# A graph layer with residual and layer norm: sixteen units of four batch rows in place of groups of two, and the diagonal term taken out of the matrix sum

## The diff under test

A unit is now four batch rows with one of the two nodes of each partition: again sixteen units of 128x512 elements. One float32 product per row multiplies by both [W[0] - W[1], W[1]] (256 columns); its first half goes out of PSUM as `hd`, scaled by the diagonal in the copy on ACT (for the first four units by POOL afterwards), and is added to x + bias on POOL (`res`). The mix has 512 columns for each load of weights and no product with `zs`. `h`, `res` and `ts` are stored with two batch rows interleaved, so that one BN statistics instruction gives two rows' mean and sum of squares, and no aggregation follows. The square root is taken for two units at a time, and the shifts are made on POOL. ACT normalises three rows of four, DVE one. All loads of x are issued at the start, into tiles of their own, and the order of the work before the first mix is changed too (`off_edge` and the scaled owner matrices are made on ACT, `rest` on POOL). The loops are unrolled. The core of the diff (of the removed lines only a few are kept):

```diff
     T = N // P
-    GB = 2
-    NG = B // GB
-    ROUNDS = NG // RING
+    GB = 4
+    S = B // GB
+    U = S * T
     C = GB * F
-    GC = T * C
     E = e.shape[1]
     CAP = 200
-    x_v = x.rearrange("(n b) (p t) f -> n p b t f", b=GB, t=T)
-    out_v = out.rearrange("(n b) (p t) f -> n p b t f", b=GB, t=T)
...
+    x_v = x.rearrange("(s b) (p t) f -> s p b t f", b=GB, t=T)
...
+        xt = [sb(f"xt{k}", [P, GB, P]) for k in range(2)]
+        h_hi = [sb(f"h_hi{k}", [P, 2, F, 2], f32r) for k in range(RH)]
+        h_lo = [sb(f"h_lo{k}", [P, 2, F, 2], f32r) for k in range(RH)]
+        hd = [sb(f"hd{k}", [P, GB, F]) for k in range(RD)]
+        xb = [sb(f"xb{k}", [P, GB, F]) for k in range(RX)]
+        res = [sb(f"res{k}", [P, 2, F, 2]) for k in range(RE)]
+        ts = [sb(f"ts{k}", [P, 2, F, 2]) for k in range(RT)]
+        ys = [sb(f"ys{k}", [P, GB, T, F]) for k in range(RY)]
+        stats = sb("stats", [P, U, 2, 2, 3])
...
+        ps_x = [ps(f"ps_x{k}", [P, GB, P]) for k in range(2)]
+        ps_h = [ps(f"ps_h{k}", [P, GB, 2, F]) for k in range(2)]
+        ps_o = [ps(f"ps_o{k}", [P, C]) for k in range(2)]
...
         block = ctx.enter_context(nc.Block())
...
+            def add_bias(u):
+                pool.wait_ge(x_sem(u), 16)
+                wait_count(pool, res_ok, u - RX + 1)
+                pool.tensor_tensor(xb[u % RX][:, :, :], xs[u // T][:, :, u % T, :],
+                                   bias_sb[:, :, :].broadcast_to([P, GB, F]), ALU.add).then_inc(biased, 1)
+            def scale_by_diagonal(u):
+                pool.wait_ge(diag_ok, 1)
+                pool.wait_ge(hd_ok, u + 1)
+                pool.tensor_scalar(hd[u % RD][:, :, :], hd[u % RD][:, :, :], diag[:, u % T:u % T + 1], 1.0,
+                                   ALU.mult, ALU.mult).then_inc(scaled, 1)
+            def residual(u):
+                pool.wait_ge(biased, u + 1)
+                if u < RAW:
+                    pool.wait_ge(scaled, u + 1)
+                pool.wait_ge(hd_ok, u + 1)
+                wait_count(pool, summed, u - RE + 1)
+                pool.tensor_tensor(res[u % RE][:, :, :, :].rearrange("p q f b -> p q b f"),
+                                   hd[u % RD][:, :, :].rearrange("p (q b) f -> p q b f", b=2),
+                                   xb[u % RX][:, :, :].rearrange("p (q b) f -> p q b f", b=2),
+                                   ALU.add).then_inc(res_ok, 1)
+            def shifts(g):
+                a, b = groups[g]
+                pool.wait_ge(bn_done, b)
+                pool.tensor_scalar(neg_mean[:, a:b, :, :], stats[:, a:b, :, :, 1], -1.0, 1.0,
+                                   ALU.mult, ALU.mult).then_inc(neg_mean_ok, 1)
+                pool.wait_ge(neg_mean_ok, g + 1)
+                pool.wait_ge(rstd_ok, g + 1)
+                pool.tensor_tensor(shift[:, a:b, :, :], neg_mean[:, a:b, :, :], rstd[:, a:b, :, :],
+                                   ALU.mult).then_inc(shift_ok, 1)
             pool.wait_ge(bias_in, 16)
-            for g in range(RING):
-                add_bias(g, g, 0)
...
-                scale_by_diagonal(s - SCALE, (s - SCALE) % RING)
+            for u in range(2):
+                add_bias(u)
+            pool.wait_ge(off_edge_ok, 1)
+            pool.wait_ge(late_ok, 1)
+            pool.tensor_tensor(rest[:, :], late[:, :], off_edge[:, :], ALU.add).then_inc(rest_ok, 1)
+            for u in range(2, RAW + 2):
+                add_bias(u)
+            for u in range(RAW):
+                scale_by_diagonal(u)
+                residual(u)
+            for k in range(RAW, U + AHEAD + 2):
+                m = k - AHEAD
+                if k < U:
+                    residual(k)
+                if m >= 2 and m % 2 == 0 and m <= U - 2:
+                    shifts(m // 2 - 1)
+                if k + 2 < U:
+                    add_bias(k + 2)
+                if m == U - 1:
+                    shifts(len(groups) - 2)
+                if m == U:
+                    shifts(len(groups) - 1)
...
+            def copy_xt(u):
+                act.wait_ge(xt_done, u + 1)
+                wait_count(act, h_done, u - 1)
+                act.activation(xt[u % 2][:, :, :], ps_x[u % 2][:, :, :], ACT.Copy).then_inc(xt_ready, 1)
+            def copy_h_hi(u):
+                wait_count(act, mixed, T * ((u - RH) // T) + T)
+                act.activation(h_hi[u % RH][:, :, :, :].rearrange("p q f b -> p q b f"),
+                               ps_h[u % 2][:, :, 1, :].rearrange("p (q b) f -> p q b f", b=2),
+                               ACT.Copy).then_inc(h_hi_ok, 1)
+            def copy_hd(u):
+                act.wait_ge(h_done, u + 1)
+                wait_count(act, res_ok, u - RD + 1)
+                if u < RAW:
+                    act.activation(hd[u % RD][:, :, :], ps_h[u % 2][:, :, 0, :], ACT.Copy).then_inc(hd_ok, 1)
+                else:
+                    act.wait_ge(diag_ok, 1)
+                    act.activation(hd[u % RD][:, :, :], ps_h[u % 2][:, :, 0, :], ACT.Copy,
+                                   scale=diag[:, u % T:u % T + 1]).then_inc(hd_ok, 1)
+            def deviation(g):
+                a, b = groups[g]
+                act.wait_ge(bn_done, b)
+                act.activation(std[:, a:b, :, :], stats[:, a:b, :, :, 2], ACT.Sqrt,
+                               bias=eps_col[:, :], scale=1.0 / F).then_inc(std_ok, 1)
+            def normalise(u):
+                act.wait_ge(shift_ok, group_of[u] + 1)
+                if u // T >= RY:
+                    act.wait_ge(y_stored[u // T - RY], 16)
+                for b in range(ROWS_ACT):
+                    q, j = b // 2, b % 2
+                    ins = act.activation(ys[u // T % RY][:, b, u % T, :], ts[u % RT][:, q, :, j], ACT.Identity,
+                                         bias=shift[:, u, q, j:j + 1], scale=rstd[:, u, q, j:j + 1])
                 ins.then_inc(normed_s, 1)
-            for g in range(3):
...
+            for k in range(AHEAD, U + AHEAD + 3):
+                m = k - AHEAD
+                if k + 1 < U:
+                    copy_xt(k + 1)
+                if k < U:
+                    copy_hd(k)
+                    copy_h_hi(k)
+                if m % 2 == 1 and m < U - 1:
+                    deviation(m // 2)
+                if m == U - 2:
+                    deviation(len(groups) - 2)
+                if m == U - 1:
+                    deviation(len(groups) - 1)
+                if 0 <= m - 2 < U:
+                    normalise(m - 2)
...
+            def transposes(u):
+                pe.wait_ge(x_sem(u), 16)
+                wait_count(pe, xt_ready, u - 1)
                 for b in range(GB):
-                    for t in range(T):
-                        ins = pe.transpose(ps_x[k % 2][:, b, t, :], xs[k][:, b, t, :], ident[:, :])
+                    ins = pe.transpose(ps_x[u % 2][:, b, :], xs[u // T][:, b, u % T, :], ident[:, :])
                 ins.then_inc(xt_done, 1)
...
+            def h_products(u):
+                pe.wait_ge(xt_ready, u + 1)
+                wait_count(pe, h_lo_ok, u - 1)
+                wait_count(pe, hd_ok, u - 1)
                 for b in range(GB):
-                    for t in range(T):
-                        ins = pe.matmul(ps_h[k % 2][:, t, b, :], xt[k][:, b, t, :], w_sb[:, 1, :], start=True, stop=True)
+                    ins = pe.matmul(ps_h[u % 2][:, b, :, :], xt[u % 2][:, b, :], w_sb[:, :, :], start=True, stop=True)
...
+            def mix(m):
+                s, t = m // T, m % T
+                pe.wait_ge(h_lo_ok, T * s + T)
+                if m < T:
                     pe.wait_ge(at_lo_ok, 1)
-                for t in range(T):
-                    for s in range(T):
-                        for n, (a, h) in enumerate(((at_hi, h_hi), (at_hi, h_lo), (at_lo, h_hi))):
-                            pe.matmul(ps_o[k % 2][:, t, :, :], a[:, s, t, :], h[k][:, s, :, :],
-                                      start=(t == 0 and s == 0 and n == 0), stop=False, skip_group_check=True)
-                pe.wait_ge(z_ready, g + 1)
-                for b in range(GB):
-                    for t in range(T):
-                        ins = pe.matmul(ps_o[k % 2][:, t, b, :], zs[k % 2][:, b, t, :], w_diff[:, :],
-                                        start=False, stop=True, skip_group_check=True)
+                wait_count(pe, summed, m - 1)
+                n = 0
+                for j in range(T):
...
+            for k in range(AHEAD, U + AHEAD):
+                if k + 1 < U:
+                    transposes(k + 1)
+                if k < U:
+                    h_products(k)
+                mix(k - AHEAD)
...
+            def split_h_lo(u):
+                dve.wait_ge(h_hi_ok, u + 1)
+                dve.tensor_tensor(h_lo[u % RH][:, :, :, :].rearrange("p q f b -> p q b f"),
+                                  ps_h[u % 2][:, :, 1, :].rearrange("p (q b) f -> p q b f", b=2),
```

(167 more changed lines are left out.)

247 lines of the change are left out of this document (67 added, 180 removed).

## The computation

```
h0 = einsum('bnf,fg->bng', x, W[0]);  h1 = einsum('bnf,fg->bng', x, W[1])
m = adj > 0
idx = cumsum(m.reshape(-1)) - 1              # edges numbered in row order
A = softmax(where(m, e[0][idx], -9e15), axis=1)
out = einsum('ij,bjg->big', A * I, h0) + einsum('ij,bjg->big', A * (1 - I), h1) + bias
y = layernorm(x + out, axis=-1)              # eps 1e-5, no gain, no shift
```

## The kernel as it stood

| what | value |
|---|---|
| median of 3 runs | 80.19 us (79.77 to 80.78) |
| span of the profiled execution | 78.2 us |
| PE busy | 67.7 us (87%) |
| DVE busy | 66.0 us (84%) |
| POOL busy | 43.3 us (55%) |
| ACT busy | 41.5 us (53%) |
| share of PE in the chain that ended last | 78% |
| issue of the last store, to the end of the span | 75.56 us, 2.6 us |
| granted TensorE clock | full up to 70 us |

### One profiled run, no edit

One profiled execution on the slowest core, in us unless ns is written; L12 is line 12 of the kernel. 1 busy time (PEld: TensorE's weight loads), 2 busy tenths in 40 slices (PEclk: granted clock), 3 DMA queues, 4 the chain that ended last, 5 costly groups with the idle time before them and its releaser, 6 DMA issues.

```text
span 78.2 us, 1887 instructions
## 1 busy us (share of the span) xinstructions
PE 67.7 (87%) x533; PEld 64.1 (82%) x533; DVE 66.0 (84%) x260; ACT 41.5 (53%) x94; POOL 43.3 (55%) x46
## 2 busy tenths in 40 slices
PE   3947999799999999999999999999999999993000
PEld 1307998698999999999999999999999999992000
DVE  1069998764499999999999999999999999999910
ACT  0330607867606193737556473939383735887740
POOL 6300599509699494866758494949395760600000
PEclk9999999999999999999999999999999999999955
DMA  1998106650003104545525282826303030333252
GB/s 19 196 297 242 17 0 193 184 159 8 0 0 102 36 0 137 139 137 135 168 100 172 96 245 71 226 85 191 125 9 134 0 134 16 118 134 134 100 203 99
DMA packets 9574, 8.92 MB, mean 114 GB/s; under 512 B 864, under 2 KB 9440, under 8 KB 9568
## 3 DMA queue, kind: packets, MB, share of 16 engines
q1 hardware_dynamic: 8592, 8.39, 35.1%
q10 hardware_dynamic: 976, 0.46, 2.6%
HBM read 4.65 MB, written 4.19 MB: 113 GB/s over the span
## 4 chain that ended last, share of the span: by engine, by line
PE 78%; DVE 8%; DMA 5%; ACT 2%; issue 2%; ACTq 1%; DVEq 0%
PE ps_o L341 30%; PE ps_o L346 18%; PE ps_h L328 17%; PE ps_x L319 10%; DMA adj_sb<-in_adj_dram 5%; ACT ys L273 2%; DVE count L413 2%; DVE stats L479 1%; DVE at_lo L516 1%; DVE neg_logit L453 1%; DVE neg_max L456 1%; DVE h_lo L462 1%; ACT at_hi L287 1%; PE ps_a L357 1%; DVE ts L471 1%
## 5 line engine op out<-in xcount | busy, mean ns | idle before, releaser
L220 POOL TENSOR_TENSOR zs<-xt,diag_row 128x512 f32<-128x512 f32 x16 | 20.4, 1278 | 17.6 <-PE ps_o L346 14.9
L213 POOL TENSOR_TENSOR xb<-xs,bias_sb 128x512 f32 (+1 forms) x16 | 21.2, 1332 | 0.3 <-DMA bias_sb<-in_L_gnn_bias_dram 0.3
L341 PE MATMUL ps_o<-h_hi,at_hi 128*128 128x256 f32 x64 | 19.3, 302 | 0.2 <-DVE at_lo L516 0.2
L328 PE MATMUL ps_h<-w_sb,xt 128*128 128x128 f32 x128 | 17.8, 285 | 0.4 <-DVE h_lo L462 0.4
L341 PE MATMUL ps_o<-h_hi,at_lo 128*128 128x256 f32 x64 | 18.2, 284 | 0.0
L341 PE MATMUL ps_o<-h_lo,at_hi 128*128 128x256 f32 x64 | 18.1, 283 | 0.0
L328 PEld LDWEIGHTS ps_h<-w_sb,xt 128*128 128x128 f32 x128 | 16.6, 200 | 0.8 <-issue 0.6
L346 PE MATMUL ps_o<-w_diff,zs 128*128 128x128 f32 x128 | 16.9, 275 | 0.0
L273 ACT ACTIVATE ys<-ts,shift,rstd 128x128 f32<-128x128 f32 x38 | 16.1, 482 | 0.0
L264 ACT ACTIVATE std<-mv,eps_col 128x4 f32<-128x4 f32 x16 | 4.8, 297 | 21.2 <-DVE mv L490 21.2
L346 PEld LDWEIGHTS ps_o<-w_diff,zs 128*128 128x128 f32 x128 | 15.7, 192 | 0.0
(11 more groups left out here) (66 smaller groups left out, 47.1 us busy)
## 6 DMA issues: line engine op xcount, KB each, us to landing
xs<-in_x_dram SPq DMA_DIRECT2D x15, 256.0 KB, 2.9
out_dram<-ys SPq DMA_DIRECT2D x15, 256.0 KB, 2.2
xs<-in_x_dram ACTq DMA_DIRECT2D x1, 256.0 KB, 4.3
adj_sb<-in_adj_dram SPq DMA_DIRECT2D x1, 256.0 KB, 3.7
out_dram<-ys SPq DMA_DIRECT2D x2, 128.0 KB, 1.8
w_sb<-in_L_gnn_W_dram ACTq DMA_DIRECT2D x1, 128.0 KB, 6.1
bias_sb<-in_L_gnn_bias_dram ACTq DMA_DIRECT2D x1, 64.0 KB, 6.4
e_col<-in_L_gnn_e_dram ACTq DMA_DIRECT2D x1, 0.5 KB, 4.7
```

What stands on the lines that cost most here:

```text
L213: pool.tensor_tensor(xb[:, g, :, :, :].rearrange("p b t f -> p (b t) f"), xs[k][:, :, :, :].rearrange("p b t f -> p (b t) f"), bias_sb[:, ...
L220: pool.tensor_tensor(zs[k % 2][:, :, :, :].rearrange("p b t n -> p b (t n)"), xt[k][:, :, :, :].rearrange("p b t n -> p b (t n)"), diag_ro ...
L328: ins = pe.matmul(ps_h[k % 2][:, t, b, :], xt[k][:, b, t, :], w_sb[:, 1, :], start=True, stop=True)
L341: pe.matmul(ps_o[k % 2][:, t, :, :], a[:, s, t, :], h[k][:, s, :, :], start=(t == 0 and s == 0 and n == 0), stop=False, skip_group_check=True)
```

## Expected

ACT, working in order and waiting twice per pair of units, was to bound the kernel: first normalisation ending near 32 us, ten steps of 4.8 to 80, drain 7, store 2.6, span 90, time 91.5 us, range 85 to 97.

## Timing with the edit

Slower: a run takes 22.6% more time than it did.

The changed kernel took 98.19 us (median of four runs, 97.37 to 100.1) against 80.38 us for the kernel before, a ratio of 1.226, 95% interval 1.212 to 1.240. The ratio and its interval compare only runs in the faster of two states in which a program here is found, so it is not quite the quotient of the two medians. The profiled execution took 97.37 us and its span is 95.6 us, against 78.2 before.

A forecast was written before the change was run, and what follows sets the result against it.

The forecast's parts named there:

- The pace of 4.8 us per unit against 3.7: Steps: ACT, in order and waiting twice per pair of units, sets 4.8 us per unit, against PE's 3.7 per group before.
- an odd step of 5.4 us: ACT, odd step: three copies 1.8, wait for statistics about 2.2, root 0.2, three rows normalised 1.2; 5.4 us.
- an even one of 4.2: ACT, even step: shift stands behind POOL's residual addition, which waits for hd; 1.1 us of waiting, 4.2 us in all.
- PE alone would need no more than before: PE: same float32 columns, so alone no more than the 58.7 us, 3.7 per group, of the kernel before.
- the halved number of mix instructions: PE's mix: the change halves its number of instructions, one ground for PE needing no more time than before.
- the first mix comes near 19 us, as before at 18.0: Before the steps: the first mix comes near 19 us, as at 18.0 in the kernel before.
- the first normalisation ends near 32 us: Early steps: with POOL still behind, ACT's first normalisation ends near 32 us; ten steps of 4.8 then bring 80.
- POOL's backlog of early additions: POOL: some 14 first additions of 1.33 or 0.7 us from about 9 us on, delaying the first normalisation.
- the drain takes 7: End of kernel: five units normalised on ACT take 7 us, before the last store of 2.6.
- the summed span of 89.6: Whole kernel: steps reach 80, drain 7, last store 2.6; given in the forecast as a span of 90 us.
- The rival of the prediction: Whole kernel: ACT's waits overlap, PE stays the limit, about 77.5 us; faster by over 2% was given 0.07.
- Its premise of a shorter mix: PE: with PE the limit, its shorter mix and a lighter drain give about 77.5 us.

## Afterwards

### Why the prediction was right in direction and mechanism, and missed its range

The prediction was 91.5 us, 85 to 97; the time was 98.19. It named the cause, and it was too short on three terms outside it.

**The main cause of the measured outcome.** In every pair of units ACT stands still twice, behind instructions that DVE and POOL do in an order they need not have: 2.21 us before the square root, because DVE splits the newest h_hi before it adds and measures an older unit, and 1.4 us before a normalisation, because POOL does the newest residual addition before the shift. ACT's next copy of xt, which PE needs, queues behind both. With DVE's order alone changed the kernel took 85.8 us, with POOL's alone 89.5, with both 84.6, against 98.2 with neither (79.2 to 80.4 for the kernel before). The stage from the first mix to the last went from 63.7 to 49.2 us with both: the two orders cost 14.5 us there, and without them the stage is shorter than the 53.1 us of the kernel before. A different order moves no work (ACT was still busy for 52.4 us with both), so more work on ACT (53.0 us busy against 41.5) is not what made the kernel slower.

**The pace of 4.8 us per unit against 3.7 was right.** It was summed from durations of the kernel before: an odd step of 5.4 us (with 2.2 of waiting) and an even one of 4.2 (with 1.1; its terms add up to 4.1). Measured were 5.24 and 4.25, 9.49 for the pair. Ten steps after the first normalisation took 47.0 us where 48 had been forecast.

**That PE alone would need no more than before was right, but not by the halved number of mix instructions.** With both orders put right PE was busy for 48.3 of the 49.2 us in which it did the sixteen mixes with the products between them, against 53.0 of 53.1 before. The waits had hidden a gain of 3.9 us. The mix has no part in it. One step of PE in the kernel before:

```profile
42.29 0.36 PE L341 MATMUL ps_o<-h_hi,at_hi 128*128 128x256 f32 x1
...
43.80 1.06 PE L346 MATMUL ps_o<-w_diff,zs 128*128 128x128 f32 x8
44.70 0.60 PE L319 MATMUL ps_x<-ident,xs 128*128 128x128 f32 x4
45.13 1.06 PE L328 MATMUL ps_h<-w_sb,xt 128*128 128x128 f32 x8
```

The next mix begins at 45.95 us, so the step lasts 3.66 us. Twelve mix instructions of 256 columns took 1.51 us here; six of 512 took 1.58 in the changed kernel with both orders put right. What changed is the diagonal term: its own products took 0.90 us for each group, and as the second half of the x products it costs 0.72 (1.54 against 0.82). A step is only 0.1 us shorter by this. The larger part of the 3.9 us is that the term now goes with the x products, and those of the first four units are done ahead of the first mix: by these durations (an estimate) 16 times 0.90 left the stage and 12 times 0.72 came in. No run tests this part by itself.

**The first step that failed: "the first mix comes near 19 us, as before at 18.0".** It came at 23.3. Two things were missed. The new order on PE puts the transposes of units 0 and 1 in front of the product that counts the edges, and the first x products in front of the owner transpose. And all 4 MB of x are now issued by 13 us, where the kernel before had issued 2 MB by 15 us, so that what is needed first shares the DMA engines with what is needed last. PE's timeline of the changed kernel:

```profile
7.99 1.07 PE L333 MATMUL ps_x<-ident,xs 128*128 128x128 f32 x4 [1.74 <-DMA xs<-in_x_dram]
8.85 0.43 PE L366 MATMUL ps_o<-count,before 128*128 128x1 f32 x2
...
9.56 3.76 PE L341 MATMUL ps_h<-w_sb,xt 128*128 128x256 f32 x8
13.11 0.31 PE L371 MATMUL ps_o<-ident_b,owner_t 128*128 128x128 bf16 x1
```

The edge count was ready at 5.65 us and its product began at 8.85, where in the kernel before it began at 6.31; the owner matrix was ready at 10.5 and its transpose began at 13.11. With PE's old order put back alone the first mix came at 21.5 us and the kernel took 95.0 us; with the large loads held back until the bias had landed as well, 19.1 and 93.2 us. In the order of these two runs that is 1.8 and 2.4 us of the 5.3 by which the first mix came later than in the kernel before, from one profile each, and the remaining 1.1 us stay open. In time, only the first of the two gains is clear of the noise.

**The second: "the first normalisation ends near 32 us".** It ended at 36.6, late by 4.6, of which 4.3 are the late first mix. The mechanism named for it, POOL's backlog of early additions, was there: ACT waited 2.87 us for the first shift.

**The third: "the drain takes 7".** It took 9.1 us from the end of the last full step (83.6) to the last normalisation (92.7). Five normalisations of 1.2 us and three roots of 0.2 make 6.6; the 2.3 us of waiting in front of the roots (1.23, 0.54 and 0.54) were left out. The last two are waits of the same kind: DVE adds and measures the next unit only after it has inverted ACT's previous root. The clock does not make the three waits: it fell during the last two mixes of the changed kernel, and with the large loads held back, where those mixes ran at the full clock, they were 1.24, 0.53 and 0.54 us. The store took 2.9 us for 2.6, which makes 4.6 - 1.0 + 2.1 + 0.3 = 6.0 us more than the summed span of 89.6. The median run lay 2.6 us above the profiled span, where 91.5 lay 1.9 above that sum: 0.7 more, 6.7 in all.

**The rival of the prediction**, that ACT's waits overlap with other work and the time is about 77.5 us, was wrong for this order. Its premise of a shorter mix did not hold either (1.58 us against 1.51). Yet its condition that PE be the limit can be made: with the orders of DVE and POOL put right, and PE's ahead of the first mix put back, the kernel took 82.3 us, 1.038 times the kernel before (1.017 to 1.060). It was still slower, by its profile, because the 3.9 us won between the first mix and the last were outweighed by a first mix 4.5 us later and a drain 2.3 us longer (9.4 us after the last mix, against 7.1). Not tried is a kernel with the two orders, the prologue's order and the held loads together.

### What to carry to other kernels

Where engines work in order in a software pipeline, write down for each instruction that another engine waits for what stands before it in its own queue: work for the newest unit in front of work for an older one makes a ring through several engines, and the pace is the length of the ring, though here no engine was busy for more than 74% of the span. An idle engine is harmless only if nothing that the bottleneck needs stands behind its wait: in the kernel before ACT waited 21.2 us for the statistics and PE was still busy throughout. Cut a slower kernel's span at the first and last use of the engine that should bound it, and work on each stage apart; an edit that only exchanges two calls on one engine tells a bad order from too much work.

### What the runs showed of the hardware that was not expected

TensorE ran at half its clock for 6 to 7 us ahead of the first mix, and the granted clock in the profile does not always show it. The changed kernel, in windows of the span (PE, PEld, DVE, ACT, POOL busy, granted clock, DMA share, GB/s):

```profile
5.00:8.00 3.00, 0.64 (x5) 0.44 (x5) 0.65 (x1) 1.12 (x2) 0.00 (x0) 1.00 0.76 171
...
9.50:13.50 4.00, 4.00 (x12) 3.07 (x13) 2.46 (x9) 0.19 (x1) 2.75 (x2) 0.50 1.08 362
```

After the warming products (to 4.8 us) PE was busy for 0.64 of 3.0 us, waiting for x, and from about 8 us on it ran at 0.5 of full speed, the 1.2 GHz level: the eight x products of unit 0 took 3.76 us, those of later units 1.89. With the large loads held back the clock stayed full and they took 1.89. The Trainium skill, page "TensorE: Matmul & The Clock Gate", section "HAM oscillation — how this bites in real kernels", says that waits for DMA between bursts of products bring the next burst to 1.2 GHz; this trace agrees, with 1.9 us more for those products.

In other profiles the clock is shown as full in this stage while the products took as long as at half clock. PE's x products in the kernel before, of the first groups and of a later one, and in the changed kernel with POOL's order alone changed:

```profile
9.03 1.91 PE L328 MATMUL ps_h<-w_sb,xt 128*128 128x128 f32 x8
...
13.02 1.06 PE L328 MATMUL ps_h<-w_sb,xt 128*128 128x128 f32 x8
```

```profile
8.97 3.76 PE L341 MATMUL ps_h<-w_sb,xt 128*128 128x256 f32 x8
```

The granted clock reads 1.00 in both, yet 1.91 against 1.06 and 3.76 against 1.89 are the durations of half speed. So the kernel before had such a slow stretch too; it is not what sets the two kernels apart, though it costs 1.9 us on the first x products now and cost 0.85 before. To tell the clock of a stretch, compare the same instruction's duration there and later.

Small loads issued beside large ones land late: the 64 KB of the bias took 8.5 us from issue to landing, against 6.4 in the kernel before, while x came in at up to 360 GB/s; with the large loads held back it took 5.0 us. How late x of unit 1 came differed from run to run: its transposes began at 7.99, 9.39 and 9.94 us in three profiles with the same load code and the same order on PE, and the first mix at 23.30, 24.23 and 25.15; in a fourth they followed those of unit 0 without a wait, and the first mix began at 22.71. The times of these kernels spread by up to 6% (83.6 to 88.4 us with DVE's order changed, where the profile with x at 9.94 us is of the slowest run), those of the kernel before by at most 2%.
